# Gated network after attention: layernorm statistics inside the attention steps, early output sums, half-batch chains and stores by batch

**Profile.** The page is one execution under the profiler, slowest core; times in us unless marked ns, Lnnn a source line. Parts: engine busy times, 40 slices in busy tenths (PEclk is TensorE's granted clock), DMA queues, the critical chain, the costliest instruction groups (busy, mean ns, idle before and its releaser), DMA issues. The chain is left out here.

```text
span 1480.2 us, 20177 instructions
## 1 busy us (share of the span) xinstructions
PE 1186.3 (80%) x7234; PEld 865.2 (58%) x7234; DVE 829.8 (56%) x1762; ACT 586.2 (40%) x1270; POOL 152.6 (10%) x210
## 2 busy tenths in 40 slices
PE   3388898898613999999977899998998997399047
PEld 2133343343612999999965567776776765387036
DVE  6568776673472111111106887787787676647961
ACT  1034443444101333333324564565465454048540
POOL 4030201000054000000024100000000000000000
PEclk9589899688655999999988999999999999799569
DMA  5442313221854656565512100000000000200001
GB/s 171 150 98 78 104 52 98 85 73 37 263 210 163 205 209 209 178 231 198 177 50 72 36 1 2 15 1 1 1 1 2 0 2 1 106 0 0 0 0 57
DMA packets 60929, 123.65 MB, mean 84 GB/s; under 512 B 10177, under 2 KB 30785, under 8 KB 60705
## 3 DMA queue, kind: packets, MB, share of 16 engines
q1 hardware_dynamic: 49776, 94.83, 19.5%
q0 software_dynamic: 9136, 23.61, 5.2%
q10 hardware_dynamic: 1920, 3.93, 0.8%
HBM read 92.46 MB, written 29.88 MB: 83 GB/s over the span
## 5 line engine op out<-in xcount | busy, mean ns | idle before, releaser
L638 DVE TENSOR_REDUCE nmax<-psum 128x1 f32<-128x512 f32 x256 | 159.8, 679 | 46.7 <-PE psum L474 46.6
L575 ACT ACTIVATE probs<-psum 128x1024 f32<-128x1024 f32 x128 | 124.6, 1022 | 153.5 <-PE psum L485 153.5
L1073 ACT ACTIVATE hidT<-psum,b1T 128x128 f32<-128x128 f32 x312 | 89.2, 369 | 179.2 <-PE psum L1037 179.1
L1094 DVE TENSOR_TENSOR y<-psum,b 128x256 f32<-128x256 f32 x39 | 16.6, 425 | 243.4 <-PE psum L1048 243.4
L1037 PE MATMUL psum<-xT,w 128*128 128x128 f32 x1248 | 147.8, 277 | 0.0
L1037 PEld LDWEIGHTS psum<-xT,w 128*128 128x128 f32 x1248 | 144.7, 194 | 0.1
L474 PE MATMUL psum<-ks,qs 50*128 50x512 f32 x256 | 110.3, 562 | 39.0 <-DMA ks<-k_scr 28.7
L1048 PE MATMUL psum<-w_all,hidT 128*128 x624 | 141.0, 379 | 0.0
L1379 ACT ACTIVATE pr<-psum,nmax 128x256 f32<-128x256 f32 (+1 forms) x256 | 132.7, 531 | 7.3 <-DVE nmax L1470 3.8
L1048 PEld LDWEIGHTS psum<-w_all,hidT 128*128 128x128 f32 x624 | 115.7, 190 | 14.1
L474 PEld LDWEIGHTS psum<-ks,qs 50*128 50x128 f32 x256 | 45.2, 217 | 128.3 <-DVE nmax L638 73.6
(11 more groups left out here) (268 smaller groups left out, 1920.8 us busy)
## 6 DMA issues: line engine op xcount, KB each, us to landing
w<-in_w SPq DMA_DIRECT2D x39, 1024.0 KB, 5.1
w_all<-in_w SPq DMA_DIRECT2D x8, 1024.0 KB, 11.8
xs_scr<-zeros POOLq DMA_DIRECT2D x8, 624.0 KB, 6.9
xs<-xs_scr SPq DMA_DIRECT2D x39, 128.0 KB, 5.0
ys_scr<-y POOLq DMA_DIRECT2D x39, 128.0 KB, 2.0
ks<-k_scr SPq DMA_DIRECT2D x32, 144.0 KB
qs<-q_scr SPq DMA_DIRECT2D x32, 136.0 KB
x_tok<-in_x SPq DMA_DIRECT2D x4, 512.0 KB, 8.9
```

What stands on the lines that cost most here:

```text
L575: nc.scalar.activation(probs[:, c % 2, 2 * p:2 * p + 2], psum[:, S2_FIRST + 2 * p:S2_FIRST + 2 * p + 2], ACT.Exp).then_inc(probs_ready, 1)
L638: v.tensor_reduce(nmax[:, i % NBUF, at:at + 1], got("max", i, s), AX.X, ALU.max, negate=True).then_inc(item_read, 1)
L1073: nc.scalar.activation(hidT[:, j % 2, m], ps_h[j % 2][:, m], ACT.Gelu_apprx_tanh, bias=bias).then_inc(T_ready, 1)
```

**Timings so far.**

| what | us |
|---|---|
| median of 3 runs | 1482.98 (1479.09 to 1483.75) |
| the profiled execution, its own time | 1481.97 |
| its span in the profile | 1480.2 |
| TensorE busy | 1186.3 (80%) |
| VectorE busy | 829.8 (56%) |
| ScalarE busy | 586.2 (40%) |

**Computes.**

```python
x = x + _L0_xattn_ref(_layernorm(x), ...)      # cross attention
x = x + _L0_ffn_ref(_layernorm(x), ...)        # 8 experts, top 2
x = x + _L1_xattn_ref(_layernorm(x), ctx, ctx, Wq, Wk, Wv, Wo)
x = x + _L1_ffn_ref(_layernorm(x), w_gate, w_up, w_down)
...
def act_qdq(x):                                # one scale for the whole tensor
    scale = jnp.maximum(jnp.max(jnp.abs(x)) / 32767, 1e-12)
    return jnp.clip(jnp.round(x / scale), -32768, 32767) * scale
# _L1_ffn_ref
x = act_qdq(x)
up = act_qdq(x @ lpbq_dequant(w_up).T)
gate = act_qdq(x @ lpbq_dequant(w_gate).T)
sig = fixed_qdq_u16(jax.nn.sigmoid(gate))
gate = act_qdq(gate * sig)
o = act_qdq(gate * up)
return o @ lpbq_dequant(w_down).T
```

**Change tried.**

- Statistics and extremes: in the last batch's attention steps VectorE takes statistics, maximum and minimum of one of the first twelve tiles a step, and then the twelve tiles' scales. The last four tiles follow as their outputs are added. In the network the first global maximum comes from those extremes, scaled per token, so only the first batch is normalised ahead of its rounding; the others follow batch by batch.
- Last output: the sums over the first seven pairs of the last batch are placed in the last two steps, in free PSUM banks; the eighth pair is added at the end.
- Chains: a transposition of the next batch stands inside each gate product; the sigmoid is started by halves of the first batch, with its table loaded by a small activation before; the up maxima stand behind the gate products on VectorE; the first batch's up rounding, gated product and last rounding go by halves.
- Transfers: the waits for the weights are separate for gate, up and down. The store goes in six transfers, the last two of one tile each, inside the network's block.

```diff
+def token_scales(nc, chain, st, keep, tiles):
+    v = nc.vector
+    ve, tmp, r = (st[n][:, tiles] for n in ("ve", "tmp", "r"))
+    chain.add(v.memset(st["carrier"][:], 0.0))
+    for i in range(tiles.start, tiles.stop):
+        chain.add(v.bn_aggr(st["mv"][:, i, :], st["stats"][:, i, :]))
+    chain.wait()
+    chain.step(v.tensor_scalar(ve, st["mv"][:, tiles, 1], LN_EPS, None, ALU.add))
+    rsqrt_steps(nc, chain, r, ve, tmp)
+    chain.add(v.tensor_copy(keep[:, K_R, tiles], r))
+    chain.step(v.scalar_tensor_tensor(out=keep[:, K_NM, tiles], in0=st["mv"][:, tiles, 0], scalar=-1.0, in1=r, op0=ALU.mult, op1=ALU.mult))
...
@@ -1280,6 +1297,22 @@
                         last = mm(out[:, 0:D], attnT[:, (b * NP1 + p) % NOUT, i * P:(i + 1) * P], wo[:, p], start=p == 0, stop=p == NP1 - 1)
                 last.then_inc(item_psum, 1)
+            def last_output(t, pairs):
+                if pairs.start:
+                    pe.wait_ge(o_read, B * NP1)
+                else:
+                    pe.wait_ge(o_read, B * NP1 - 1)
+                    if t == 0:
+                        wait_read(order[-TPB - 1])
+                    else:
+                        pe.wait_ge(exp_ready, N_UNITS if t == 3 else N_UNITS - 1)
+                out = item_bank(("y", B - 1, t))[:, 0:D]
+                for p in pairs:
+                    last = mm(out, attnT[:, ((B - 1) * NP1 + p) % NOUT, t * P:(t + 1) * P], wo[:, p], start=p == 0, stop=p == NP1 - 1)
+                if pairs.stop == NP1:
+                    last.then_inc(item_psum, 1)
             def ramp_read():
                 pe.wait_ge(item_kept, kept[RAMP[-1]])
                 pe.wait_ge(item_split, split[RAMP[-1]])
@@ -1334,13 +1367,20 @@
             for n in range(N_STEPS):
                 item(item_at(n, False))
                 turn_probs(2 * n)
+                if n == N_STEPS - 1:
+                    last_output(1, EARLY)
                 two_scores(2 * n + 2)
                 turn_probs(2 * n + 1)
                 item(item_at(n, True))
+                if n == N_STEPS - 2:
+                    last_output(0, EARLY)
                 product(2 * n)
+                if n == N_STEPS - 1:
+                    last_output(2, EARLY)
                 product(2 * n + 1)
+            last_output(3, EARLY)
             for t in range(TPB):
-                item(("y", B - 1, t))
+                last_output(t, range(NP1 - 1, NP1))
         @block.scalar
         def _(act):
@@ -1438,6 +1478,7 @@
                 b, d = n // STEPS + 1, n % STEPS
...
@@ -1454,6 +1495,23 @@
                     dve.wait_ge(item_psum, number["h", b - 1, KC - 1] + 1)
                     for i in range(TPB):
                         normalise(b, i)
+            def extremes(first, tiles):
+                x = x_tok[:, first:first + tiles]
+                chain.add(v.tensor_reduce(keep[:, K_MAX, first:first + tiles], x, AX.X, ALU.max))
+                chain.add(v.tensor_reduce(keep[:, K_MIN, first:first + tiles], x, AX.X, ALU.min))
+            def network_statistics(d):
+                past = (B - 1) * TPB
+                if d < past:
+                    dve.wait_ge(item_split, split["y", d // TPB, d % TPB])
+                    chain.add(v.bn_stats(st_next["stats"][:, d, :], x_tok[:, d]))
+                    extremes(d, 1)
...
+            for i in range(TPB):
+                t = (B - 1) * TPB + i
+                finish_item(("y", B - 1, i))
+                dve.wait_ge(item_split, split["y", B - 1, i])
+                chain.add(v.bn_stats(late_stats[:, i, :], x_tok[:, t]))
+                extremes(t, 1)
+            chain.wait()
...
-    HALF_CH = CH // 2
+    HALF_CH, TURN_M = CH // 2, 2
+    STORES = [(b * TPB, (b + 1) * TPB) for b in range(B - 1)] + [(NT - TPB, NT - 2), (NT - 2, NT - 1), (NT - 1, NT)]
...
+        def by_tokens(t, half):
+            return t.rearrange("p (m n) -> p m n", m=MF)[:, :, half * S // 2:(half + 1) * S // 2]
...
+                sp.dma_start(w[:].bitcast(F32).rearrange("p a n -> p (a n)"), w_scr[n]).then_inc(s["gate_in" if n < 2 else "up_in"], 16)
+            sp.dma_start(wdT[:].rearrange("p a n -> p (a n)"), w_scr[4]).then_inc(s["down_in"], 16)
+            tiles = out_dram.rearrange("b (t p) d -> p (b t) d", p=P)
+            for first, last in STORES:
+                sp.wait_ge(s["y_read"], last)
+                sp.dma_start(tiles[:, first:last], x_tok[:, first:last]).then_inc(s["stored"], 16)
+            sp.wait_ge(s["down_in"], 16)
+            sp.wait_ge(s["stored"], 16 * len(STORES))
...
+                elif b == 0:
+                    pe.wait_ge(s["up_in"], 16 * 2)
...
+                    if n == 0 and m == TURN_M and b + 1 < B:
+                        turn(b + 1)
             turn(0)
-            turn(1)
-            pe.wait_ge(s["w_in"], 16 * 5)
...
+                    pe.wait_ge(s["o"], c + 2 if c or i >= TPB // 2 else 1)
...
+            def sigmoid(c, part, n):
+                act.wait_ge(s["a"], n)
+                nc.scalar.activation(gate[:, c, part], a16[:, c % 2, part], ACT.Sigmoid, scale=S_G).then_inc(s["sig"], 1)
+                act.wait_ge(s["sig"], n)
                 if c >= 2:
                     act.wait_ge(s["gated"], c - 1)
-                nc.scalar.activation(b16[:, c % 2], gate[:, c], ACT.Copy, scale=65536.0).then_inc(s["b"], 1)
+                nc.scalar.activation(b16[:, c % 2, part], gate[:, c, part], ACT.Copy, scale=65536.0).then_inc(s["b"], 1)
...
+            for b in range(B):
+                keep_product(0, b, 0, TURN_M + 1)
+                if b + 1 < B:
+                    high(b + 1)
+                if b + 2 < B:
+                    rounded(b + 2)
+                keep_product(0, b, TURN_M + 1, MF)
+            nc.scalar.activation(warm[:], scale[:], ACT.Sigmoid).then_inc(s["table"], 1)
+            for half in range(2):
+                sigmoid(0, HALVES_CH[half], half + 1)
+            keep_product(1, 0)
+            for c in range(1, B):
+                sigmoid(c, EVERY_CH, c + 2)
+                keep_product(1, c)
...
+            for half in HALVES_CH:
+                nc.scalar.activation(u16[:, 0, half], up[:, 0, half], ACT.Copy, scale=I_U).then_inc(s["u"], 1)
+            for c in range(1, B):
                 if c >= 2:
-                    act.wait_ge(s["o_product"], c - 1)
+                    act.wait_ge(s["o_product"], c)
...
+            for half in range(2):
+                act.wait_ge(s["final"], half + 1)
+                nc.scalar.activation(by_tokens(gate[:, 0], half), by_tokens(a16[:, 0], half), ACT.Copy, scale=S_O).then_inc(s["o"], 1)
...
+            chain.add(v.tensor_copy(st["stats"][:, late], late_stats))
+            chain.wait()
+            token_scales(nc, chain, st, keep, late)
+            chain.step(v.tensor_tensor(ends[:], keep[:, K_MAX:K_MIN + 1], keep[:, K_R:K_R + 1].to_broadcast([P, 2, NT]), ALU.mult))
+            chain.step(v.tensor_tensor(ends[:], ends[:], keep[:, K_NM:K_NM + 1].to_broadcast([P, 2, NT]), ALU.add))
+            v.tensor_reduce(mx1[:, 0:1], ends[:].rearrange("p a n -> p (a n)"), AX.X, ALU.max, apply_absolute_value=True).then_inc(s["mx_ready"], 1)
+            normalise(0)
+            dve.wait_ge(s["gmax_ready"], 1)
             chain.step(v.tensor_scalar(scale[:], gmax[:, 0:1], 1.0 / QMAX16, SCALE_MIN, ALU.mult, ALU.max))
             chain.step(v.reciprocal(inv[:], scale[:]))
             for b in range(B):
+                dve.wait_ge(s["ln_done"], b + 1)
                 v.tensor_scalar(h16[:, b * TPB:(b + 1) * TPB], hn[:, b * TPB:(b + 1) * TPB], inv[:], None, ALU.mult).then_inc(s["h16_ready"], 1)
-            low(0)
...
+                if b:
+                    low(b - 1)
+                if b + 1 < B:
+                    normalise(b + 1)
...
+            for half in HALVES_CH:
+                first_round(0, half)
+            first_round(1, EVERY_CH)
...
+                if c == 0:
+                    for i, half in enumerate(HALVES_CH):
+                        dve.wait_ge(s["b"], i + 1)
+                        last = v.tensor_tensor(gate[:, 0, half], a16[:, 0, half], b16[:, 0, half], ALU.mult)
+                else:
+                    dve.wait_ge(s["b"], c + 2)
+                    last = v.tensor_tensor(gate[:, c], a16[:, c % 2], b16[:, c % 2], ALU.mult)
+                last.then_inc(s["gated"], 1)
                 dve.wait_ge(s["gated"], c + 1)
                 if c + 2 < B:
-                    first_round(c + 2)
+                    first_round(c + 2, EVERY_CH)
                 absmax(2, c, gate[:, c])
+                kept_max(1, up, c)
...
+            for half in HALVES_CH:
+                v.tensor_scalar(a16[:, 0, half], gate[:, 0, half], T0, None, ALU.mult).then_inc(s["a2_first"], 1)
...
+                    for i, half in enumerate(HALVES_CH):
+                        dve.wait_ge(s["a2_first"], i + 1)
+                        dve.wait_ge(s["u"], i + 1)
```

(122 more changed lines are left out.)

5 lines of the change are left out of this document (removed).

**Predicted.** The prediction took a serial tail behind attention, from last outputs to the store, to set the end; savings of 12.5 + 4 + 1 + 2.2 + 5.5, about 25 us, gave 1457.5 us, between 1450 and 1466.

**Effect.** Run time went down by 1.6%.

The changed kernel took 1457.49 us (median of 4 runs, 1456.38 to 1459.19) against 1481.03 us before (4 runs, 1476.91 to 1483.75): a ratio of 0.9844, 95% interval 0.9816 to 0.9873, or 23.5 us less. The profiled execution of the changed kernel took 1456.6 us, with a span of 1454.9 us.

The account below looks back on a forecast made before the run.

Parts of the forecast that it names:

- the sigmoid: Network, behind the gate product: starts some 6 us earlier and by halves; with the up maximum moved behind it, 4 us remain.
- the store: End of the kernel, behind the last addition: the store shrinks to one tile, saving 5.5 us.
- the late steps: Last batch's attention steps: the first twelve tiles' statistics load steps where VectorE was busy 16.50 of 20 us; charged 3 us.
- the network's start: Stretch to the first gate product: 27.4 us falls to 11 to 12, saving 16; 12.5 after charges for statistics and transposition.
- the end of the attention block: Attention's tail: ends about where it did, as VectorE's some 1.4 us a late tile offsets the hidden output matmuls.
- a later transposition: Transposition after the first gate product begins: a small cost subtracted, with the 3 us, from the 16 us saved.
- TensorE's gaps: Last two attention steps: of about 14 us of output matmuls placed there, 4 to 5 us hide in TensorE's idle time.
- halves of the up rounding: Network, first batch's up rounding done by halves: saves 1 us.
- the last rounding: Network, last rounding (2.86 us on ScalarE, and VectorE's part) done by halves: saves 2.2 us.

**Why the prediction met the time, and where its sum was wrong.**

- **The main cause of the gain**: shortened waits behind attention, above all those of the store and of the elementwise rounds, and less surely those from the late steps to the gate product. The store behind the last addition fell from 8.8 to 2.65 us (6.1 us; with one transfer put back that tail took 8.5 us). The elementwise rounds between the second all-reduce and the down product fell from 91.1 to 84.7 us (6.5 us; put back, they took 91.1 us again). From the late attention steps to the second all-reduce 7.5 us were gained. Less 1.2 us in the down product, the changed stretches give 18.9 us of the 25.3 us between the two profiles. Some of that is not the change's work: in a profile of the kernel before with the two new tensors allocated but unused, the same stretches, counted from a copy of attention outputs ahead of the first added work, took 345.6 us against 348.3 us before and 329.5 us changed. Against that profile the changed stretches give 16.1 us, and 3.7 us instead of 7.5 up to the second all-reduce.
- **The total was met by offsetting errors.** The forecast was 25 us from the changed stretches alone, and 1457.5 us; measured were 1457.49 us, but 16 to 19 us from those stretches and 6.4 us, in the two profiles, from code that the diff does not touch. That the time came out within 0.1 us of the forecast is luck. In two larger sets of runs the kernel before took 1478.2 us (17 runs) and 1480.5 us (7 runs), not the 1482.98 us from which the forecast subtracted.
- **Step that failed: the network's start.** The forecast gave 12.5 us to the removal of statistics and normalising ahead of the first gate product, including 3 us paid in attention. It measured 7.5 us with all its parts, the early sums among them, and of these 2.5 us are the clock's (see the end of the attention block). The first gate product did come 16.5 us after the block's start instead of 27.1, but 11 to 12 us were forecast. The missing term is GpSimd: VectorE had its maximum 4.2 us after the block's start and the all-reduce began at 10.2. With one all-reduce added 440 us earlier it began at 4.3, and the first gate product at 11.2 us, so the forecast's length was right but for a first call that was not in it. The Trainium skill, "GPSIMD Engine Reference", section "2.1 Instruction dispatch", says that the first call to a freshly loaded kernel costs about 6 us with no visible instruction. The trace agrees: the early call waited 5.94 us. Before, VectorE had its maximum only 19 us after the block's start, and the all-reduce followed 0.1 us behind it, so no such wait stood on the path.
- **Step that was undersized: the late steps.** The forecast charged 3 us for the first twelve tiles' statistics; the steps grew by 4.4 us, and with the statistics taken out again they shrank by 4.3. Two things add up there: TensorE waited 9.2 us for VectorE instead of 6.3, and after a stretch in which it was busy only 1.40 of 4 us (1232 to 1236 us) its granted clock was 0.50 (1236 to 1238 us), near 1.2 GHz; without the statistics it stayed at 1.00 from 1232 to 1246 us. The stretch from the first gate product to the second all-reduce, where a later transposition had been charged 0.5 us, grew by 1.3.
- **What the statistics' move is worth.** Taken back alone, it cost only 1.0 us (1458.5 us), since 4.3 us in the steps, about 4 us of VectorE work behind the last output and the wait for GpSimd all went away with it. The early sums taken back alone cost 2.7 us, part of it perhaps the clock's. The two depend on each other: with late sums VectorE waited 1.93 us ahead of each of the last three tiles, so its added 1.0 us a tile was hidden there, and with early sums it stands behind the last matmul. The two taken back together were not run.
- **The end of the attention block** was forecast to stay where it was. From the copy of the last pair but one it came 2.5 us earlier, but the kernel before ran that tail partly at a granted clock of 0.55, near 1.2 GHz (the window from 1250 to 1255 us, clock third from the end):

```profile
1250.00:1255.00 5.00, 4.21 (x27) 3.48 (x28) 0.00 (x0) 1.19 (x2) 0.00 (x0) 0.55 0.02 3
```

With the two new tensors added to it, unused, the clock there was 1.00 and the same tail took 25.6 us, as the changed kernel's 25.9. The forecast holds. The estimate that 4 to 5 us of the output matmuls would hide in TensorE's gaps fits the runs: with the sums put back behind the last step, TensorE's last matmul ended 5.5 us later, some 2 us of it with a lower clock (0.50 for about 6 us).

- **The terms that held**: 4 us for the sigmoid measured 3.4, 1 us for halves of the up rounding 1.0, 2.2 us for the last rounding 2.1, and 5.5 us for the store 6.1. The 1.2 us more in the down product are no cost of the change as far as is shown: among the nine profiles it took 43.1 to 44.6 us, and 44.4 us in the kernel before with the two new tensors unused.
- **The code ahead.** The first attention ran at other clocks in the two profiles. Windows from 175 to 190 us (clock third from the end), before and then after:

```profile
175.00:190.00 15.00, 13.11 (x46) 6.21 (x46) 7.41 (x14) 4.53 (x5) 1.41 (x4) 0.54 0.34 92
```

```profile
175.00:190.00 15.00, 13.99 (x74) 6.62 (x68) 10.95 (x21) 6.92 (x8) 0.41 (x2) 0.90 0.33 91
```

TensorE was busy for nearly as long (13.11 and 13.99 us), but at 0.54 (close to 1.2 GHz) it ran 46 matmuls instead of 74 at 0.90. That is part of the 6.4 us. Adding the two new tensors, unused, to the kernel before made it 4.8 us faster (1473.4 against 1478.2 us), while moving them behind the first attention in the changed kernel left it at 1458.3 us. So up to some 5 us of the gain may belong to this build and not to the changed work; what in the build does it is open.

**What to carry to other kernels.**

Work moved out of a serial head costs again where it lands: count it in the steps that take it, behind the last producer, and against what else was hidden by it, and undo each part alone, since one part can hide another. When a head gets shorter, look for each engine's first use of something in it; a call made earlier, for nothing, can take the load off the path. Before a sum is called confirmed by a total, compare the stretch ahead of the change in both traces.

**What the hardware showed beyond that.**

- GpSimd's first all-reduce waited 5.94 us when it was called in attention. In the changed kernel it began only 10.2 us after the start of the network's block, where the weights were in transfer, and 8.7 to 11.0 us after it in the four other kernels that have the same start. Whether that transfer lengthens the load was not tried.
- With unchanged instructions ahead of the last attention, the nine profiles (of seven experiments and the two kernels) reach the same matmul, the first of the experts' products, up to 11.5 us apart, at 466.4 to 477.9 us. The latest of them had the lowest mean granted clock over the first 480 us (0.75), and the highest clock (0.82) went with 467.1 us. A difference of 5 us between two medians of this kernel says little without the stages.
